# A graph network on one core: the carry step and the node products in one block, node gathers by direct indices over three PSUM banks, input rows in chunks

**Profiler page.** The page is one execution under the profiler, slowest core; times in us unless marked ns, Lnnn a source line. Parts: engine busy times, 40 slices in busy tenths (PEclk is TensorE's granted clock), DMA queues, the critical chain, the costliest instruction groups (busy, mean ns, idle before and its releaser), DMA issues. The chain is left out here.

```text
span 5138.4 us, 23833 instructions
## 1 busy us (share of the span) xinstructions
PE 1134.4 (22%) x4119; PEld 728.1 (14%) x4119; DVE 3334.7 (65%) x6972; ACT 435.9 (8%) x1091; POOL 3548.0 (69%) x3661
## 2 busy tenths in 40 slices
PE   4233321116233221006222210007900000000005
PEld 3122211114111110005111100005500000000003
DVE  4777777665444444436345533337579999999997
ACT  4000000002000000004000000005300000000001
POOL 0777777764777777764777777763377777777764
PEclk9555555557555555558555555558955555555557
DMA  4566656653566666655666666654377787777773
GB/s 132 186 208 204 204 202 205 204 190 108 200 214 210 209 212 207 204 194 172 216 201 212 213 214 208 204 183 122 139 225 243 244 243 243 244 244 244 242 225 115
DMA packets 331366, 1039.45 MB, mean 202 GB/s; under 512 B 71129, under 2 KB 132198, under 8 KB 297808
## 3 DMA queue, kind: packets, MB, share of 16 engines
q0 software_dynamic: 206896, 619.92, 40.1%
q1 hardware_dynamic: 124320, 418.01, 22.2%
HBM read 649.96 MB, written 388.11 MB: 202 GB/s over the span
## 5 line engine op out<-in xcount | busy, mean ns | idle before, releaser
L489 POOL DMA_INDIRECT G<-tab,ix x2349 | 2317.9, 987 | 725.8 <-issue 671.0
L519 DVE SCALAR_TENSOR_TENSOR G<-G,pass_lists 128x256 f32<-128x256 f32 x2349 | 1035.2, 477 | 1441.1 <-DMA G<-tab,ix 1440.8
L1503 POOL DMA_INDIRECT kv<-kvtab,dst_ix x936 | 885.9, 947 | 285.1 <-issue 271.7
L611 PE MATMUL tail<-ident,h 128*128 128x128 f32 x294 | 95.4, 427 | 1064.2 <-DVE U L580 1045.2
L1692 PE MATMUL trio<-ident,state 128*128 128x128 f32 x6 | 2.0, 430 | 1313.6 <-DVEq L1714 1313.6
L1552 DVE TENSOR_TENSOR kv<-kv,wide 128x3072 f32<-128x3072 f32 x78 | 261.2, 3349 | 35.7 <-DMA kv<-kvtab,dst_ix 34.4
L1568 DVE TENSOR_REDUCE s<-kv 128x96 f32<-128x3072 f32 x78 | 260.9, 3345 | 0.0
L876 PE MATMUL trio<-hot 128*128 128x196 bf16 x783 | 143.1, 367 | 504.9 <-DVE hot L855 504.9
L1314 POOL DMA_INDIRECT pool<-hist,nix x147 | 138.7, 944 | 114.0 <-DVE nix L1320 82.9
L611 PEld LDWEIGHTS tail<-ident,h 128*128 128x128 f32 x294 | 42.1, 201 | 1170.6 <-issue 1150.3
L594 ACT ACTIVATE hT<-tail 128x256 f32<-128x256 f32 x147 | 56.3, 383 | 1674.5 <-PE tail L611 1674.5
(11 more groups left out here) (350 smaller groups left out, 3547.1 us busy)
## 6 DMA issues: line engine op xcount, KB each, us to landing
hist<-G SPq DMA_DIRECT2D x261, 1152.0 KB, 4.8
G<-tab,ix POOLq DMA_INDIRECT x2349, 3.0
ahist<-state SPq DMA_DIRECT2D x78, 408.0 KB, 4.2
tab<-o SPq DMA_DIRECT2D x147, 128.0 KB, 1.8
kv<-kvtab,dst_ix POOLq DMA_INDIRECT x936, 3.8
h<-tab SPq DMA_DIRECT2D x98, 128.0 KB, 5.1
G<-tab SPq DMA_DIRECT2D x98, 128.0 KB, 2.4
kvtab<-okv SPq DMA_DIRECT2D x49, 256.0 KB, 2.0
```

Source lines behind the costliest of these rows:

```text
L489: g.indirect_dma_start(G[b][:, k, :], None, tab, bass.IndirectOffsetOnAxis(ix[:, b, k:k + 1], 0)).then_inc(s_eg[b].sem, 16)
L519: ins = v.scalar_tensor_tensor(out=G[b][:, k, :], in0=before, scalar=reset[:, at:at + 1], in1=G[b][:, k, :], op0=ALU.add, op1=ALU.max)
L611: t = pe.transpose(self.turned[:, k * P:(k + 1) * P], self.h[:, b, k * P:(k + 1) * P], ident[:, :])
L1503: g.indirect_dma_start(kvs[n % KB][:, k, :], None, kvtab, bass.IndirectOffsetOnAxis(dst_ix[:, at:at + 1], 0)).then_inc(s_kv[n % KB], 16)
```

**Starting point.**

| | before |
|---|---|
| median of 3 runs | 5135.96 us |
| profiled execution, own time | 5140.19 us |
| its span | 5138.4 us |
| PE busy | 1134.4 us (22%) |
| DVE busy | 3334.7 us (65%) |
| ACT busy | 435.9 us (8%) |
| POOL busy | 3548.0 us (69%) |
| DMA, mean over the span | 202 GB/s |

**Task.**

```python
def _pool_max(h, edge_src, edge_dst):             # per node: max over its incoming edges
    pooled = jax.ops.segment_max(h[edge_src], edge_dst, num_segments=N)
    return jnp.where((cnt > 0)[:, None], pooled, 0.0)

# first layer, on h = relu(layernorm(x))
h1 = relu(h @ Wp1.T + bp1);  p1 = _pool_max(h1, src, dst)
a  = relu(concat([h, p1]) @ Wm1.T + bm1);  p2 = _pool_max(a, src, dst)
y2 = relu(concat([a, p2]) @ Wm2.T + bm2);  a2 = layernorm(y2 + a) * g2 + b2
p3 = _pool_max(a2, src, dst)
y3 = relu(concat([a2, p3]) @ Wm3.T + bm3)
x  = x + layernorm(y3 + a2) * g3 + b3
# second layer, on h = relu(layernorm(x)): attention over the same edges, 8 heads
x  = x + segment_softmax_attention(h, src, dst) @ Wo + bo
```

**Modification.** The start block is gone: its work moves into the block of the first `project`, where `x` arrives in seven chunks of up to seven tiles, each with its own semaphore, and the first weights are issued behind the first chunk. Edge lists (split at a multiple of 16 rows) and the later weights are issued from POOL's queue. `carry_max` becomes a class `Carry` whose parts run at the head of the block of `combine`; its gathers wait for nothing on DVE, `found` is no longer cleared, and the flags (`blocked`) are computed once, in the first carry, and kept. `nix` and its DVE copies go; the gathers take columns of `node_ix` directly. In `combine` the transposed and product banks are three each (`PRODUCT`) where they were two (`TURNED`). The last stage, `finish`, also loses its copies. Cut to its core:

```diff
-        nix = sb(top, "nix", [P, UN], I32)
...
+        s_rows = [sem(f"s_rows{c}") for c in range(NT // UN)]
+        s_lists = sem("s_lists")
+        loads = 6
+        class Start:
...
+            def pool(self, g):
+                zrow, pad2 = self.zrow, self.pad2
+                g.memset(X[:, NT - 1, :], 0.0).then_inc(s_const, 1)
+                g.memset(eps[:, :], EPS).then_inc(s_const, 1)
+                g.memset(ident[:, :], 0.0).then_inc(s_const, 1)
+                g.wait_ge(s_const, 3)
+                g.affine_select(out=ident[:, :], in_=ident[:, :], compare_op=ALU.not_equal, fill=1.0,
+                                base=0, pattern=[[-1, P]], channel_multiplier=1).then_inc(s_const, 1)
+                g.memset(src_ix[:, :], PAD).then_inc(s_const, 1)
+                g.memset(dst_ix[:, :], PAD).then_inc(s_const, 1)
+                g.memset(zrow[:, :], 0.0).then_inc(s_const, 1)
+                g.memset(pad2[:, :], PAD).then_inc(s_const, 1)
+                g.memset(row_node[:, :], PAD).then_inc(s_const, 1)
+                g.memset(ones[:, :], 1.0).then_inc(s_const, 1)
+                g.wait_ge(s_const, 10)
+                g.memset(zrow[:, D + D:D + ACC], 1.0).then_inc(s_const, 1)
+                whole = (P - 1) // 16 * 16
+                for dest, v in ((src_ix, src), (dst_ix, dst)):
+                    for first, last in ((0, whole), (whole, P - 1)):
+                        g.dma_start(dest[first:last, 0:CH], v[first * CH:last * CH].rearrange("(p j) -> p j", j=CH)).then_inc(s_lists, 16)
+                    g.dma_start(dest[P - 1:P, 0:LASTE], v[(P - 1) * CH:E].rearrange("(p j) -> p j", p=1)).then_inc(s_lists, 16)
+                for dest, source in self.weights:
+                    g.dma_start(dest, source).then_inc(s_lists, 16)
+            def rows(self, sp, c):
+                tiles = min(UN, NT - 1 - c * UN)
+                sp.dma_start(X[:, c * UN:c * UN + tiles, :], x[c * UN * P:(c * UN + tiles) * P, :].rearrange("(t p) f -> p t f", p=P)).then_inc(s_rows[c], 16)
+            def sync(self, sp):
+                for c in range(1, NT // UN):
+                    self.rows(sp, c)
+                sp.wait_ge(s_const, 1)
+                sp.dma_start(X[0:TAIL, NT - 1, :], x[(NT - 1) * P:N, :]).then_inc(s_rows[NT // UN - 1], 16)
+            def small(self, sp):
...
+            def await_rows(self, v, t):
+                if t % UN == 0:
+                    c = t // UN
+                    v.wait_ge(s_rows[c], 16 if c < NT // UN - 1 else 32)
...
+                    def arrived(i, u):
+                        start.await_rows(v, i * UN + u)
+                        yield from stats(i, u)
...
                     def _(sp):
+                        if start:
+                            for c in counts:
+                                sp.sem_inc(c.sem, UN)
+                            start.rows(sp, 0)
                         for dest, source in now:
                             sp.dma_start(dest, source).then_inc(s_misc2.sem, 16)
+                        if start:
+                            start.sync(sp)
                         for dest, source in later:
                             sp.dma_start(dest, source).then_inc(s_load, 16)
                             load_base[0] += 16
+                        if start:
+                            start.small(sp)
...
+        class Carry:
+                self.made = room[:, 0:self.all]
+                self.scanned = room[:, self.all:(1 + KC) * self.all].rearrange("p (k n) -> p k n", k=KC)
+                self.found = room[:, (1 + KC) * self.all:(1 + KC) * self.all + C * D].rearrange("p (c f) -> p c f", c=C)
...
+            def tensor(self, pe):
+                for k in range(KC):
+                    for c in range(C):
+                        t = pe.transpose(self.chains_of(bank[k][:, 0:self.all])[:, c, :], self.last[:, c, k * P:(k + 1) * P], ident[:, :])
+                t.then_inc(s_pe.sem, 1)
+                if self.first:
+                    pe.wait_ge(s_dve.sem, s_dve.base + 1)
+                    pe.matmul(bank[7][:, 0:self.all], ones[:, :], self.made, start=True, stop=True).then_inc(s_pe.sem, 1)
+                pe.wait_ge(s_dve.sem, s_dve.base + self.first + 1)
+                for c in range(C):
                     for k in range(KC):
+                        t = pe.transpose(self.carried[:, c, k * P:(k + 1) * P], self.chains_of(self.scanned[:, k, :])[:, c, :], ident[:, :])
+                t.then_inc(s_pe.sem, 1)
+                pe.wait_ge(s_dve.sem, s_dve.base + self.first + 2)
+            def vector(self, v):
+                chain.link(v.memset(self.scanned[:, :, 0:1], NEG))
+                if self.first:
+                    chain.link(pass_flags(v, flag, self.made, C))
                     v.sem_inc(s_dve.sem, 1)
                     v.wait_ge(s_pe.sem, s_pe.base + 2)
+                    chain.link(v.tensor_scalar(self.blocked[:, :], bank[7][:, 0:self.all], NEG, None, ALU.mult))
+                else:
+                    v.wait_ge(s_pe.sem, s_pe.base + 1)
+                for k in range(KC):
+                    chain.inc(v.tensor_tensor_scan(self.scanned[:, k, 1:self.all], self.blocked[:, 0:self.all - 1], bank[k][:, 0:self.all - 1], NEG, ALU.add, ALU.max))
+                v.wait_ge(chain.sem, chain.base)
+                v.sem_inc(s_dve.sem, 1)
+                v.wait_ge(s_pe.sem, s_pe.base + self.first + 2)
+                v.wait_ge(s_misc.sem, self.m0 + 16 * C)
+                chain.link(v.tensor_tensor(self.found, self.carried, self.found, ALU.max))
+                v.sem_inc(s_dve.sem, 1)
+            def pool(self, g):
+                for c in range(C):
+                    g.indirect_dma_start(self.found[:, c, :], None, hist, bass.IndirectOffsetOnAxis(fix_ix[:, c:c + 1], 0),
+                                         bounds_check=EMPTY - 1, oob_is_err=False).then_inc(s_misc.sem, 16)
+                g.wait_ge(s_dve.sem, s_dve.base + self.first + 2)
+                for c in range(C):
+                    g.indirect_dma_start(hist, bass.IndirectOffsetOnAxis(fix_ix[:, c:c + 1], 0), self.found[:, c, :], None,
+                                         bounds_check=EMPTY - 1, oob_is_err=False).then_inc(s_misc.sem, 16)
+                g.wait_ge(s_misc.sem, self.m0 + 32 * C)
...
+                    carry.pool(g)
                 def gather(i, u):
-                    g.wait_ge(c_ix.sem, c_ix.of(i, u))
+                    t = i * UN + u
                     g.wait_ge(c_T.sem, c_T.of(i - 1, u))
-                    g.indirect_dma_start(pool[:, u, 0:width], None, table, bass.IndirectOffsetOnAxis(nix[:, u:u + 1], 0)).then_inc(s_gat[u].sem, 16)
+                    g.indirect_dma_start(pool[:, u, 0:width], None, table, bass.IndirectOffsetOnAxis(rows_of[:, t:t + 1], 0)).then_inc(s_gat[u].sem, 16)
                 staged(g, NT, UN, [(0, gather)])
-        def place_ix(v, rows_of):
-            def stage(i, u):
-                v.wait_ge(s_gat[u].sem, s_gat[u].base + i * 16)
-                v.tensor_copy(nix[:, u:u + 1], rows_of[:, bass.ds(i * UN + u, 1)]).then_inc(c_ix.sem, 1)
-            return stage
...
+                def turned(u):
+                    return bank[PRODUCT[u]][:, 0:D]
                 def small(u):
-                    return bank[2 + TURNED[u]][:, 0:D]
+                    return bank[3 + PRODUCT[u]][:, 0:D]
                 @blk.vector
                 def _(v):
                     stats, recip, _ = norm_stages(v, None, lambda i, u: y[:, u, :])
+                    if nodes:
+                        nodes.start(v)
+                    carry.vector(v)
...
-                    stages = [(0, place_ix(v, node_ix)), (5, join)]
+                    stages = [(5, join)]
...
+                    carry.tensor(pe)
                     def turn(i, u):
                         pe.wait_ge(s_gat[u].sem, s_gat[u].base + (i * 16 + 16))
-                        pe.wait_ge(c_hT.sem, c_hT.of(i, prior(u, TURNED)))
+                        pe.wait_ge(c_hT.sem, c_hT.of(i, prior(u, PRODUCT)))
                         for k in range(KC):
-                            t = pe.transpose(ps_T(u)[:, k * P:(k + 1) * P], pool[:, u, k * P:(k + 1) * P], ident[:, :])
+                            t = pe.transpose(turned(u)[:, k * P:(k + 1) * P], pool[:, u, k * P:(k + 1) * P], ident[:, :])
                         t.then_inc(c_T.sem, 1)
                     def multiply(i, u):
                         pe.wait_ge(c_hT.sem, c_hT.of(i, u))
-                        pe.wait_ge(c_y.sem, c_y.of(i, prior(u, TURNED)))
+                        pe.wait_ge(c_y.sem, c_y.of(i, prior(u, PRODUCT)))
...
-                    staged(v, NT, UN, [(0, place_ix(v, node_ix2)), (3, divide), (7, join)])
+                    staged(v, NT, UN, [(3, divide), (7, join)])
...
+                    sp.wait_ge(s_lists, (6 + 13) * 16)
...
+                project([(lambda k: w_p1[:, k, :], ps_small)], emit1, 1, store1, 1, now, [], start=Start(t, later))
...
```

(100 more changed lines are left out.)

**Predicted.** The prediction took the start as waiting for its block's end, carries as bound by their chain, and combines as nearly filled by PE and DVE; 44 + 11 + 10 = 65 us off 5136 gave 5071 us, range 5056 to 5090.

**Outcome.** New time over old: 0.9856, so faster.

The changed kernel took 5062.66 us (median of 4 runs, 5058.09 to 5063.63), against 5135.52 us for the kernel before (4 runs, 5133.89 to 5139.02): 72.9 us less, a ratio of 0.9856 with a 95% interval of 0.9844 to 0.9867. The profiled execution has a span of 5061.3 us, 77.1 us shorter than the one before.

A forecast was written before the change was run, and what follows sets the result against it.

The forecast's parts named there:

- The start, first step: Start of kernel: with chunks the first statistics should start near 7 us instead of 56.1 us, 49 us earlier.
- The start, second step: First projection: a tile each 1.3 us, slower than chunks arrive; 5 us off for queued stores and DMA competition, net 44 us.
- one barrier that chunks would remove: Start of kernel: first statistics wait for the block's end at 56.1 us, though the row load was issued at 1.5 us.
- The feared slower end: Before first max pass: 19 late POOL transfers cost over 65 us beyond the projection's end, about 5150 us; slower given 0.015.
- The carries: 11 us: Three carry steps: gathers about 2 us earlier, block boundary and copy some 1.6 us more; three times 3.6 us.
- The combines: only small gaps to fill: Combine stages: third bank and free-running gathers win about 4 us each in second and third, nothing in first.
- The last stage: 2 us: Last stage: third bank, free-running gathers and one short DVE copy less per tile were to win 2 us.

**Why the prediction was right, and which of its terms were not.**

**Main cause.** The kernel is 72.9 us faster, 77.1 us between the two profiled executions, for two reasons of equal size. The stages before the first max pass became 30.6 us shorter, of which 27.4 us come with the old start block kept, when nothing but the 127-row loads of the two edge lists is split at row 112; whether the chunks would have won as much without that split was not tested. And the three combine stages became 31.8 us shorter, mainly because the node gathers no longer wait for an index copy on DVE: with the copies put back alone the combines take 29.4 us more.

**The total** was forecast as 5071 us, range 5056 to 5090, and came out at 5062.7. The hit is in part luck, for two large errors in it partly cancel: 44 us were forecast for the start and 30.6 came, 8 us for the combines and 31.8 came.

**The start, first step: statistics near 7 us.** Right: 7.0 us.

**The start, second step: tiles are slower than the arrival of chunks, so the loads stay ahead, less 5 us for the stores.** This step failed. The forecast named both things that hold the projection up, stores behind loads and lists beside them, but they cost 18.5 us and not 5: the projection took 87.8 us from its first statistics instead of 69.3. The chunk time of 3 us came from a stretch in which the row load ran all but alone. Now the lists and weights on POOL's queue moved beside it, and the second chunk was first used 9.4 us after the first one. Above all, the stores stood behind all chunks on SP's queue: the first was issued at 35.5 us, and DVE waited 13.7 us to reuse its slot. With the last four chunks, and the small stores behind them, issued between the stores of the projection, that wait was 3.3 us, the max pass began 9.3 us earlier, and the kernel took 84.7 us less than before instead of 72.9. That is half of the 18.5 us; in that run DVE still waited 6.8 us for later chunks and 3.3 for the store, and what of the other half is due to them was not tested.

**What held the old start.** The prediction read the 56.1 us ahead of the first statistics as one barrier that chunks would remove. The row load was at full rate only until about 22 us (349 GB/s); from 25 to 55 us the DMA share was 0.06 to 0.10, about one engine in 16, at 21 to 36 GB/s. With the lists split at 112 rows and the block otherwise as before, the share was 0.87 from 20 to 25 us and the projection started at 28.5 us. The Trainium skill's page "DMA: Bandwidth & Descriptors", section "Why a DMA increments its semaphore by 16 and not by 1", says that a transfer uses the largest number of engines up to 16 that divides its slowest dimension, and names 127 partitions as a case that runs on one. The trace agrees, with its share of 0.06.

**The feared slower end:** the 19 transfers issued from POOL landing so late that the max pass waits, at about 5150 us (with its own 65 us on top of 5071 it would be 5136). It did not come: POOL had issued them all by 16 us, and by kind they landed 8 to 11 us after their issue.

**The carries: 11 us.** The mechanism was right, the size somewhat high: 7.5 us, 2.3 to 2.6 each instead of 3.6 (2 for gathers that start earlier, 1.6 for the block boundary and the copy). The boundary and the copy gave 1.4 to 2.0 us. The gathers start 1.5 us earlier, but the maximum behind them only 0.4 us in the first carry, where it now waits for PE's chain, and 1.1 to 1.2 us in the other two.

**The combines: only small gaps to fill, 4 us each for the second and third, nothing for the first.** This step failed. It took busy shares of 19.0 us (PE) and 18.4 us (DVE) in 20 as nearness to a limit, and counted 12 tiles there. Twelve gathers start in that stretch, but only 11 tiles are joined (89 matmuls at 8 a tile), 1.8 us apart. After the change a tile takes 1.52 us at a share of 20.0, nearly without exception, so much of the 19.0 was not work. The second and third combine won 11.1 and 10.7 us. The first, forecast at nothing, won 10.0 us: its tiles went from steps of 1.28 to 3.1 us to an even 1.28. The Trainium skill's page "Perfetto Trace Analysis", section "Identifying the Most-Contended Engine", says that matmul busy share is no good measure of how near TensorE is to its limit; this trace agrees, 89 matmuls at 19.0 us and 108 at 20.0.

**Why the copies cost so much.** A copy takes 0.14 us, but overlaps its neighbours on DVE: the usual step between tiles in the second and third combine is 1.59 us with copies and 1.52 without, an estimate of 3.4 us over 49 tiles, and in the first combine the shortest step is 1.28 us either way. The rest of the 7.5 to 11.9 us per combine is waiting. The copy stands in DVE's program beside the join of a tile five before it. When a join is late, the copy, the gather (0.94 us to issue, 2.9 to land), the transpose and the next join are late too. With copies PE's weight loads waited 30 times for a gather in the second combine, 18.4 us in all; with direct indices twice, 2.0 us. The waits are shown; that they close such a loop is argued from the program's order.

**The third bank** is worth less and only with the copies gone: with two banks and direct indices the combines were 10.6 us longer, by one step of 2.1 us in seven where two tiles in a row share a bank. With the copies kept, the third bank won at most 31.8 - 29.4 = 2.4 us, hardly more than the 1.8 us by which the same combines differ between runs. The two costs overlap, as 29.4 and 10.6 us are together more than the 31.8 won. The Trainium skill's page "Perfetto Trace Analysis", section "Optimizing Tensor Performance", advises rotating independent matmul groups through different banks; the rotation fails here for one tile in seven, and that step of 2.1 us instead of 1.52 is what it costs.

**The last stage: 2 us.** 2.5 us came, where the new last stage varies by 1.8 us between runs; no run tests it alone.

**What to carry to other kernels.**

Before a load phase is overlapped, look at the DMA share along it: a tail at one sixteenth of the engines was mended here by splitting a transfer, and that alone gave nine tenths of what the whole new start gave. When loads are moved under a compute stage, put the first stores ahead of the loads that are not yet needed. Gathers whose indices are known should wait for nothing but their buffer; and the gap between tiles, from one instruction's start to the next tile's, tells more of what a stage can still win than the busy share of its best stretch.

**What the runs showed of the hardware.**

While the new start stalls, PE's clock falls as well. PE stood idle from 30 to 40 us, and its granted clock fell from 1.00 to 0.50 (from 2.4 to 1.2 GHz), where it still was when work came back. From 45 to 50 us, at 0.68 on average, PE was busy throughout with 22 matmuls; in the next 5 us, at 1.00, it did 30. The kernel after, by stretches of 5 us:

```profile
25.00:30.00 5.00, 2.44 (x14) 1.76 (x12) 0.49 (x2) 0.83 (x3) 0.00 (x0) 1.00 1.00 320
...
35.00:40.00 5.00, 0.00 (x0) 0.00 (x0) 0.00 (x0) 0.00 (x0) 0.00 (x0) 0.50 0.79 268
40.00:45.00 5.00, 2.36 (x7) 1.91 (x8) 3.27 (x18) 3.16 (x9) 0.00 (x0) 0.50 0.25 84
45.00:50.00 5.00, 5.00 (x22) 4.03 (x21) 3.46 (x19) 2.71 (x8) 0.00 (x0) 0.68 0.16 54
50.00:55.00 5.00, 5.00 (x30) 4.26 (x28) 5.00 (x30) 4.84 (x15) 0.00 (x0) 1.00 0.34 111
```
